# First gate's steps placed among the first batch's row maxima, and the first key split placed before two other GpSimd steps

## The edit

The gate's scores and logits move from bank 2 to the bank of sums (6), which nothing else uses this early. Four of the nine gate steps stay in stage -2 and five move into stage -1, at places 0, 2, 4, 6 and 8; the maxima no longer wait for the logits. Stage -1 gets a table of its own (FIRST), with the projections of batch 1 from place 9 on and the fetch of its strips at 26; choose0, count0, scan0 and the sends move to later places. On GpSimd the normalisation constants of token group 2 and the clearing of the value buffers come behind the first key's split.

```diff
--- before.py
+++ after.py
@@ -136,6 +136,7 @@
 UNITS = (H * QT, 10 * QUADS)
 PLACES = 32
 FROM_CHIP = 3
+FIRST_GATES = 4
 BANKS, RING, MAX_BANK, SUM_BANK, MISC_BANK = 8, 3, 3, 6, 7
 
 MISC = {
@@ -157,6 +158,12 @@
 }
 
 
+FIRST = {
+    9: [("zTa", 2)], 10: [("zT", 2)], 13: [("q", 2)], 15: [("k", 2)], 17: [("v", 1)], 19: [("z", 1)],
+    22: [("shift", 1, 0)], 26: [("fetch", 2, 0)],
+}
+
+
 NEXT1 = {
     **MISC[0], 1: [], 2: [("ln3a", -2)], 3: [("ln3b", -2)], 9: [], 11: [], 6: [("x2T", -2)], 7: [("logits", -2)],
 }
@@ -194,9 +201,10 @@
 
 
 EXTRA = {
-    -2: {5: [("rstd0", 0, 2)], 7: [("rstd0", 0, 3)], **{8 + i: [("gates", 0, i)] for i in range(NB + 1)}},
-    -1: {0: [("choose0", 0, 0)], 2: [("choose0", 0, 1)], 4: [("count0", 0)], 5: [("scan0", 0), ("wide", 0)], 9: [("fold", 0)], 14: [("slots0", 0)], 17: [("weigh0", 0)],
-         18: [("send0", 0, 0)], 22: [("send0", 0, 1)], 26: [("send0", 0, 2)], 30: [("send0", 0, 3)]},
+    -2: {7: [("rstd0", 0, 2), ("rstd0", 0, 3)], **{8 + i: [("gates", 0, i)] for i in range(FIRST_GATES)}},
+    -1: {**{2 * i: [("gates", 0, FIRST_GATES + i)] for i in range(NB + 1 - FIRST_GATES)},
+         10: [("choose0", 0, 0)], 11: [("choose0", 0, 1)], 12: [("count0", 0), ("scan0", 0), ("wide", 0)], 14: [("fold", 0)], 17: [("slots0", 0)], 19: [("weigh0", 0)],
+         20: [("send0", 0, 0)], 24: [("send0", 0, 1)], 28: [("send0", 0, 2)], 31: [("send0", 0, 3)]},
     0: {2: [("send0", 0, 4)], 10: [("send0", 0, 5)], 14: [("send0", 0, 6)], 18: [("send0", 0, 7)], 26: [("positions", 0)]},
     2: {24: [("masks", 0)]},
     NB - 3: routed(0, (12, 14, 16, 18), 20, (22, 24, 25), 27, 29, 31),
@@ -275,7 +283,7 @@
 
     def misc(place):
         for k in range(2):
-            for step in ({NB: LAST0, ROUTE1: NEXT1}.get(b, MISC[0]) if k == 0 else MISC[1]).get(place, []):
+            for step in ({-1: FIRST, NB: LAST0, ROUTE1: NEXT1}.get(b, MISC[0]) if k == 0 else MISC[1]).get(place, []):
                 if not live(step[1]) or layer(step[1]) != k or step[0] == "load" and b + step[1] < FROM_CHIP:
                     continue
                 if step[0] == "fetch":
@@ -580,8 +588,6 @@
                             ahead = RING - 1
                             if b == -1:
                                 mbank, ahead = banks[:, 2 + n.at("max_in") % 4, :], 2
-                                if mi == 0:
-                                    setup["logits_ready"](pe)
 
                             def score_piece(i):
                                 slot, kt, lo, hi, at = score_pieces[i]
@@ -643,6 +649,7 @@
                             setup["gates_tensor"](pe, arg)
                         if name == "count0":
                             setup["casts_ready"](pe)
+                            setup["logits_ready"](pe)
                             experts0["route_tensor"](pe)
                         if name == "fold":
                             claim()
@@ -1341,13 +1348,13 @@
             pe.wait_ge(sems["xnT"], s)
             for t in range(QT):
                 at = ((s - 1) * QT + t) * E0
-                mm = pe.matmul(banks[:, 2, at:at + E0], xn_T[(s - 1) % 2][:, t * P:(t + 1) * P], wg[:], start=True, stop=True)
+                mm = pe.matmul(banks[:, SUM_BANK, at:at + E0], xn_T[(s - 1) % 2][:, t * P:(t + 1) * P], wg[:], start=True, stop=True)
             mm.then_inc(sems["scored"], 1)
 
     def gates_scalar(act, s):
         if s == NB:
             act.wait_ge(sems["scored"], NB)
-            act.activation(logits, banks[:, 2, :].rearrange("p (t e) -> p t e", t=NT), ACT.Copy).then_inc(sems["logits"], 1)
+            act.activation(logits, banks[:, SUM_BANK, :].rearrange("p (t e) -> p t e", t=NT), ACT.Copy).then_inc(sems["logits"], 1)
             return
         act.wait_ge(sems["xT"], s + 1)
         if s >= 2:
@@ -1421,8 +1428,9 @@
         pool.wait_ge(sems["moments"], i + 1)
         link(pool.tensor_scalar(veps[:, lo:hi], moments[:, lo:hi, 1], EPS, None, ALU.add))
         pool.tensor_tensor(rstd[:, lo:hi], veps[:, lo:hi], const["minus_half"][:, 0:hi - lo], ALU.pow).then_inc(sems["rstd"], 1)
-        if i >= 2:
-            pool.memset(strips["v"][i - 2][:], 0.0).then_inc(sems["values"], 1)
+        if i == 3:
+            for half in range(2):
+                pool.memset(strips["v"][half][:], 0.0).then_inc(sems["values"], 1)
 
     def pool(pool):
         pool.memset(zero_rows[:], 0.0).then_inc(sems["row_fill"], 1)
```

## The computation

```python
xn = _layernorm(x)                       # all 8 batches
# attention of layer 0, 16 heads, batch by batch
scores = q @ k.T ; a = softmax(scores)   # needs each row's maximum, 512 keys
# experts of layer 0, over all 4096 rows at once
gate = softmax(xn @ Wg)                  # 16 experts
idx  = argmax(gate)
loc  = running count of earlier rows with the same idx   # slot within the expert
dispatched[idx, loc] = xn                # rows are sent to their expert
h = relu(dispatched @ w1) ; out = h @ w2
```

## Where the time went without the edit

| what | value |
| --- | --- |
| measured time, median of 3 runs | 1175.59 us (1173.96 to 1183.0) |
| the profiled execution | 1165.36 us, span 1163.4 us |
| busy over the span | PE 85%, DVE 68%, ACT 56%, POOL 50% |
| split of the first key on POOL (four operations) | 25.37 to 29.11 us |
| its rows issued for storing (SP) | 29.14 to 32.88 us; strips fetched from 34.72 |
| last normalised tokens done (DVE) | 35.35 us |
| gate steps on PE (L1336, L1344) | start at 31.05, 33.53, 35.98, 38.44, 40.89; last ends 45.21 us |
| logits out of the bank (ACT L1350) | 45.25 to 45.85 us |
| scan0 on POOL | 58.84 to 69.50 us |
| split of query 1, of key 1 on POOL | 55.14 to 58.90, 69.44 to 73.23 us |
| loads for the experts, issued by SP | from 141.25 us, the rows from 145.30 |

### One profiled run, no edit

The page is one execution under the profiler, slowest core; times in us unless marked ns, Lnnn a source line. Parts: engine busy times, 40 slices in busy tenths (PEclk is TensorE's granted clock), DMA queues, the critical chain, the costliest instruction groups (busy, mean ns, idle before and its releaser), DMA issues. The chain is left out here.

```text
span 1163.4 us, 22918 instructions
## 1 busy us (share of the span) xinstructions
PE 992.5 (85%) x7466; PEld 536.7 (46%) x7466; DVE 789.9 (68%) x2434; ACT 646.7 (56%) x1252; POOL 576.4 (50%) x670
## 2 busy tenths in 40 slices
PE   4747899998989898887988878786999899899887
PEld 3612279543333333332333344444989654445443
DVE  5597842578888888878776755764444587788741
ACT  1204732566767676755756644444444476667665
POOL 5276500246456473727678887752000165545574
PEclk8667999999999999998999977888999999999998
DMA  5852467642324150412414142233888544354221
GB/s 147 212 156 75 136 178 208 218 119 57 91 47 101 31 116 4 103 33 56 98 53 103 46 102 75 46 93 119 250 253 255 153 113 117 81 136 109 68 61 46
DMA packets 121864, 129.81 MB, mean 112 GB/s; under 512 B 13920, under 2 KB 104864, under 8 KB 121536
## 3 DMA queue, kind: packets, MB, share of 16 engines
q1 hardware_dynamic: 115184, 115.37, 37.4%
q0 software_dynamic: 6144, 12.60, 4.1%
q10 hardware_dynamic: 432, 0.52, 0.2%
HBM read 82.54 MB, written 52.35 MB: 116 GB/s over the span
## 5 line engine op out<-in xcount | busy, mean ns | idle before, releaser
L777 ACT ACTIVATE a_probs<-ps_banks 128x512 f32<-128x512 f32 x512 | 278.8, 600 | 126.7 <-PE ps_banks L588 121.8
L588 PE MATMUL ps_banks<-q_strip,k_strip 53*128 53x512 bf16 (+3 forms) x1024 | 280.2, 352 | 71.3 <-DVE a_neg_max L888 27.2
L888 DVE TENSOR_REDUCE a_neg_max<-ps_banks 128x1 f32<-128x512 f32 x448 | 283.8, 682 | 63.3 <-PE ps_banks L595 58.4
L595 PE MATMUL ps_banks<-k_strip,q_strip 51*128 51x512 bf16 (+3 forms) x1024 | 287.4, 361 | 26.1 <-DVE a_neg_max L885 18.7
L894 DVE CUSTOM_DVE_ANT_0 a_masked<-ps_banks,mask_wide 128x384 bf16<-128x384 f32 (+3 forms) x512 | 223.2, 486 | 81.4 <-PE ps_banks L595 64.0
L779 ACT ACTIVATE a_probs<-ps_banks 128x512 f32<-128x512 f32 x256 | 144.8, 604 | 83.7 <-PE ps_banks L546 77.2
L1078 POOL DMA_INDIRECT tokens<-made,at x96 | 93.1, 970 | 174.7 <-DMA made<-work 122.6
L588 PEld LDWEIGHTS ps_banks<-q_strip,k_strip 53*128 53x128 bf16 x1024 | 72.4, 95 | 163.8 <-issue 64.1
L629 PE MATMUL ps_banks<-a_probs,v_aug 128*32 128x512 f32 x1024 | 139.8, 618 | 0.5 <-ACT a_o_strip L784 0.2
L595 PEld LDWEIGHTS ps_banks<-k_strip,q_strip 51*128 51x128 bf16 x1024 | 72.0, 95 | 133.7 <-ACT a_probs L777 60.8
L545 PE MATMUL ps_banks<-mask_kq,ident_halves 64*128 64x256 bf16 (+1 forms) x320 | 79.5, 259 | 0.0
(11 more groups left out here) (259 smaller groups left out, 1735.5 us busy)
## 6 DMA issues: line engine op xcount, KB each, us to landing
work<-in_pack SPq DMA_DIRECT2D x39, 450.0 KB, 3.4
q_rows<-a_q_parts SPq DMA_DIRECT2D x96, 128.0 KB
k_rows<-a_k_parts SPq DMA_DIRECT2D x96, 128.0 KB
q_strip<-q_rows SPq DMA_DIRECT2D x64, 192.0 KB
k_strip<-k_rows SPq DMA_DIRECT2D x64, 192.0 KB
work<-in_w SPq DMA_DIRECT2D x32, 256.0 KB, 3.1
sent<-in_zeros SPq DMA_DIRECT2D x14, 512.0 KB, 7.8
work<-sent SPq DMA_DIRECT2D x55, 128.0 KB, 3.2
```

Of the source, the lines that this page charges most:

```text
L588: mm = pe.matmul(sbank[:, at:at + hi - lo], k_now[rows(js, ROW_END), slot, kt * P:(kt + 1) * P], q_now[rows(js, ROW_END), slot, lo:hi], st ...
L595: mm = pe.matmul(mbank[:, at:at + hi - lo], q_next[rows(jm, ROW_SHIFT), slot, qt * P:(qt + 1) * P], k_next[rows(jm, ROW_SHIFT), slot, lo:h ...
L777: act.activation(probs[si // 4 % 2][:, si % 4, :], bank, ACT.Exp).then_inc(sems["probs"], 1)
L888: dve.tensor_reduce(neg_max[:, half, qt, hd:hd + 1], bank, AX.X, ALU.max, negate=True).then_inc(sems["max_out"], 1)
```

## Timing with the edit

The kernel now needs 0.61% more time.

The changed kernel takes 1183.16 us (median of 42 executions, 1175.5 to 1191.31), the kernel before 1175.4 us on the same chips (42 executions, 1165.83 to 1185.1). The ratio is 1.0061 with a 95% interval of 1.0045 to 1.0078, so the change costs 5 to 9 us, 7.2 us by the ratio.

The account below looks back on a forecast made before the run. The prediction took stage -1 to be bound by VectorE, but the later routing chain to delay the experts (151.5 plus 4 us). With the rest shifted as it is, 1175.6 + 3.5 = 1179 us, between 1171 and 1186 us.

Parts of the forecast that it names:

- The hole in front of the maxima would be filled: Stage -1, VectorE: its 11.3 us idle before the first maximum fills; about 12 of 32 reductions precede the one-hot, not 3.
- The logits would come near 51 and the one-hot near 59 us: Stage -1, routing: logits near 51 instead of 45.9 us, one-hot near 59 instead of 54.5 us.
- The price of the interleaving: Stage -1, TensorE: five gate steps of 2.45 us alternate with two pairs of maxima of 0.6 us each.
- The maxima would end 1 us sooner: Stage -1, VectorE: the maxima end only about 1 us sooner, not 7 to 10.
- The wait for the scan: Stage -1, VectorE: with six pairs and 2 us more to do meanwhile, it waits some 4 us before the slots.
- The sends would start near 79.5 us: GpSimd: sends start near 79.5 instead of 74.9 us, the scan going ahead of both 3.8 us splits of batch 1.
- The chain would run on as it is and end 4 us later: GpSimd: sends paced by their own landing; sends, splits and positions end some 4 us after the earlier 140.9 us.
- The saving would turn into a longer wait of TensorE for the experts' rows: After stage 0, TensorE: the 1.5 us wait for rows grows; the experts start at 151.5 plus 4 us.
- The rest would shift as it is: Rest of the kernel: shifts unchanged, 1175.6 + 3.5 = 1179 us.

## Afterwards

### Why the prediction was right in its direction and half the size

The forecast was 1179 us, slower by 3.5 us, with a range of 1171 to 1186; the kernel took 1183.16 us, slower by 7.2 us (ratio 1.0061, interval 1.0045 to 1.0078).

The main cause, as the traces show it: the logits come 7.3 us later (45.8 to 53.1 us in the profiles from one chip), and what hangs on them, the one-hot, the scan, the slots, the sends of rows to the experts and the experts' loads, gives back all that the earlier maxima save and more. 5.0 of the 7.3 us are the matmuls of the maxima between the gate's steps on TensorE, the other 2.3 us come with the new order on GpSimd. The one-hot is 6 to 8 us late (54.5 to 62.3 us in one pair of profiles, 55.4 to 61.4 in the other), the expert stage starts 5.0 us later in the pair from one chip (155.0 to 159.9 us), and at the first normalisation behind it the lag is 5.8 us (226.1 to 231.9 us). The part that a time shows by itself is the transfer that was moved: with the first half of the next batch's strips fetched earlier again, the time fell by 4.1 us (95% interval 1.3 to 6.8). The new order on GpSimd alone, without the interleaving, gave a ratio of 1.0018 (0.999 to 1.0046). The interleaving with the old order on GpSimd gave 1.0108 (1.0066 to 1.015), but there TensorE stood 8.1 us in front of the first maxima, for strips that came late, which it doesn't in the changed kernel.

- **The hole in front of the maxima would be filled.** Right: the first reduction came at 36.6 to 37.0 instead of 46.7 us, and 12 of 32 ran before the one-hot, where 3 had.
- **The logits would come near 51 and the one-hot near 59 us.** Too early by 2 and 3 us. The price of the interleaving was sized well: a gate step with its two pairs of maxima was to take 2.45 and 1.2 us, and took 3.54. What was put at nothing is the effect of the new order on GpSimd on VectorE. The gate steps that come first started 1.4 to 2.6 us late: normalising eight token tiles on VectorE took 3.7 to 4.0 us beside GpSimd's split of the first key instead of 2.1 us, and one later normalisation step took 3.76 us beside GpSimd's two clearings in one go. With that order alone in the kernel before, the logits came 2.7 us late. The last 0.3 to 0.9 us of the late one-hot lie between the logits and it.
- **The maxima would end 1 us sooner.** Wrong, the step that failed: they ended 1.6 us later in one pair of profiles (96.8 to 98.4) and 4.0 in the other (95.4 to 99.4). VectorE's waits fell only from 13.7 to 11.2 us in the first of these and not at all in the other, since TensorE became the limit at 36 to 53 us, and its work grew by 3.9 us. The wait for the scan was foreseen (4 us, measured 2.0 and 3.8), the longer slots were not: from the first operation of the slots to the send list VectorE took 5.6 us, where it took 2.9 to 4.0 before, because GpSimd now runs the two splits of batch 1 beside the whole of it, where before one split ended midway.
- **The sends would start near 79.5 us.** Measured 82.0 and 82.9 us; the order (scan, both splits, sends) was right, and the 3 us are those of the one-hot.
- **The chain would run on as it is and end 4 us later.** Mis-sized: it ended 8.9 and 11.8 us later. The two halves of the next batch's strips are now fetched in one go (eight transfers issued from 91.9 to 95.7 us), and the group of sends behind them waited 8.2 and 6.6 us, where it had waited 2.8 and 3.0. With the first half fetched ahead of the shift instead, the wait was 4.3 us, TensorE did not wait for rows any more, and the ratio fell from 1.0072 to 1.0029 on one chip (intervals 1.0038 to 1.0106 and 1.0003 to 1.0055). That a chain 8.9 us late made the experts only 5.0 us late was luck: in that execution of the kernel before the experts' loads stood behind other transfers in SyncE's queue until 143.8 us, 3.8 us after the chain had ended.
- **The saving would turn into a longer wait of TensorE for the experts' rows.** Right in kind: 1.6 us became 4.2, in the other pair 1.5 became 7.4. But it is only one of the parts. With the last 3.7 us of GpSimd's chain moved into its idle time that wait was gone and the ratio was still 1.0041 (1.0011 to 1.007), as the stage before the experts itself ended late, at 157.2 us. The same move in the kernel before gave 0.9985 (0.996 to 1.001).
- **The rest would shift as it is.** Not quite: a long wait in front of the expert stage costs in it too. Behind the wait of 4.2 us the granted clock was 0.70 in its first 10 us, and it took 72.0 us up to the first normalisation behind it; in the three kernels in which TensorE didn't wait for rows these were 1.00 and 69.4 us. Behind that, in the pair from one chip the lag stayed between 5.8 and 6.7 us from 232 to about 500 us and then drifted; single executions of the same kernel drift by as much, so the rest of that pair's 11 us isn't put down to the change.

Open: that the late one-hot carries most of the loss is read from traces; no time shows it. With the argmax placed right behind the last gate step, the one-hot came at 58.5 and the expert stage at 154.3 us, which should have brought back most of the loss, but the ratio was 1.0051 (1.0019 to 1.0082), against 1.0061 for the change. Its interval holds 1.002 as well as 1.008, and its profiled execution was 3 us shorter than its median. How the loss divides between the late end of stage -1 and the late rows is not settled to better than 2 or 3 us. The change with both remedies, the early argmax and the fetch taken apart, was not run.

The granted clock as a whole is a small part at most. On the chip of the second pair its mean over an execution was 0.917 in the kernel before (23 executions) and 0.915 in the changed one (12). Within each of the two, an execution with a mean clock lower by 0.01 took 5.5 to 6 us more, so the difference is worth about 1 of the 8 us between the two kernels there.

The longer slots are seen in VectorE's timeline, second profile of the changed kernel: steps on 32 numbers a partition, beside GpSimd's splits, whose own steps take 0.6 to 1.2 us:

```profile
75.01 1.07 DVE L1639 TENSOR_SCALAR work<-work 128x32 f32<-128x32 f32 x1
76.11 0.64 DVE L1640 TENSOR_SCALAR work<-work 128x32 f32<-128x32 f32 x1
...
77.01 1.03 DVE L1643 TENSOR_TENSOR work<-work,consts 128x32 f32<-128x32 f32 x1
```

GpSimd's timeline beside them:

```profile
74.89 1.15 POOL L1043 TENSOR_TENSOR a_rest<-a_q_whole,a_q_parts 128x512 f32<-128x512 f32 x1
76.11 0.61 POOL L1044 CAST a_q_parts<-a_rest 128x512 bf16<-128x512 f32 x1
76.80 1.19 POOL L1045 TENSOR_TENSOR a_q_parts<-a_rest,a_q_parts 128x512 bf16<-128x512 f32 x1
```

In the second profile of before the same three steps took 0.90, 0.18 and 0.19 us; the split beside them ended at 74.0 us, under the first of them. The Trainium skill, SBUF — State Buffer, section "SBUF: two separate sides", says that VectorE, in its two-port modes or with two inputs in SBUF, and GpSimd contend for one port pair, and that the instruction which starts first holds it until it ends while the other engine is blocked. By that rule such a step of VectorE ends only behind the GpSimd step that it meets, and the trace agrees: the three end at 76.08, 76.75 and 78.04 us, GpSimd's at 76.04, 76.72 and 77.99.

### What to carry to other kernels

A hole on the busiest engine is worth filling with work that leaves the engine feeding it free: here TensorE, without a gap from 36 to 53 us, paid for VectorE's early maxima with the logits, on which a longer chain hung. Before moving steps in a list that all engines walk in order, follow the latest-ending chain across engines (here argmax, scan, slots, sends, loads) and keep its head where it was. When a transfer is put later, look at what it now leaves together with: behind two fetches in one go a group of sends waited 3.6 and 5.3 us longer, and taking the fetches apart gave back 2.3 us of that wait.

### What the runs showed of the hardware that was not expected

- VectorE's operations stretch beside GpSimd's even where both are small: 1.03 instead of 0.19 us for a step on 32 numbers a partition, 4.0 instead of 2.1 us for eight normalisations of 128x128, and 3.76 instead of 0.33 us for one of them beside two clearings of 128x2048.
- A wait of TensorE can cost more than itself: behind the wait of 4.2 us for the experts' rows the granted clock was 0.70 over the next 10 us, and the stage behind it took 72.0 instead of 69.4 us. The wait alone doesn't decide it: behind 1.6 us the clock was 0.83 in one execution of the kernel before, behind 1.5 us 1.00 in another.
- What a part of a change is worth depends on its company: the first key's split put first gave 1.0018 (0.999 to 1.0046) in the kernel before, no gain, while leaving it out of the changed kernel raised the ratio from 1.0072 to 1.0108.
- The kernel before took 1175.4 to 1176.5 us (medians) on some chips and 1186.0 us on another, and two of its executions differed by 3.5 us at the expert stage; a loss of 7 us is told by ratios on one chip, not by two traces.
